# First layer round of a graph network: gathers during the clears, table stores on ScalarE, first loads in front of the clears

**Profiler page.** One profiled execution on the slowest core, in us unless ns is written; L12 is line 12 of the kernel. 1 busy time (PEld: TensorE's weight loads), 2 busy tenths in 40 slices (PEclk: granted clock), 3 DMA queues, 4 the chain that ended last, 5 costly groups with the idle time before them and its releaser, 6 DMA issues. The chain is left out here.

```text
span 7386.4 us, 157168 instructions
## 1 busy us (share of the span) xinstructions
PE 6334.9 (86%) x49135; PEld 3554.4 (48%) x49135; DVE 6398.1 (87%) x9424; ACT 2938.5 (40%) x4203; POOL 5423.0 (73%) x5636
## 2 busy tenths in 40 slices
PE   2999999999799999999789999999967777777776
PEld 2555555555455555555445555555534444444444
DVE  5899999999599999999779999999977888888886
ACT  2333333334234333343334333433324554545453
POOL 3777777777677777777677777777767777777774
PEclk9999999999799999999889999999968888888886
DMA  9344444444244444444334444444423444444442
GB/s 360 93 116 117 117 113 117 119 113 114 57 115 120 113 116 119 115 112 119 93 77 117 116 119 115 113 118 116 116 67 114 133 133 133 134 132 134 129 134 85
DMA packets 1183261, 885.54 MB, mean 120 GB/s; under 512 B 803667, under 2 KB 956310, under 8 KB 1182806
## 3 DMA queue, kind: packets, MB, share of 16 engines
q1 hardware_dynamic: 747782, 381.93, 18.8%
q0 software_dynamic: 180848, 191.17, 12.3%
q10 hardware_dynamic: 254304, 308.44, 11.9%
HBM read 506.58 MB, written 374.35 MB: 119 GB/s over the span
## 5 line engine op out<-in xcount | busy, mean ns | idle before, releaser
L700 POOL DMA_INDIRECT G<-table,idx x5232 | 4997.5, 955 | 1617.8 <-issue 1611.1
L1026 PE MATMUL psN<-oh,pieces 128*64 128x512 bf16 x36456 | 4227.1, 389 | 31.2 <-DVE big L1525 15.8
L1337 DVE TENSOR_SCALAR oh<-away 128x1026 bf16<-128x1026 int16 (+1 forms) x5765 | 3234.5, 623 | 124.8 <-PE psN L1026 35.4
L1026 PEld LDWEIGHTS psN<-oh,pieces 128*64 128x64 bf16 x36456 | 2068.9, 112 | 1953.7 <-issue 209.3
L819 ACT ACTIVATE psN<-pre 128x512 f32<-128x512 f32 x588 | 353.8, 602 | 2757.4 <-DVE pre L1378 2665.8
L1384 DVE TENSOR_TENSOR_SCAN sT<-keep,sT,psN 128x512 f32<-128x512 uint8 x588 | 747.4, 1271 | 51.2 <-ACT psN L819 47.4
L1369 DVE TENSOR_TENSOR_SCAN afill<-keep,afill,psV 128x512 f32<-128x512 uint8 x588 | 747.8, 1272 | 21.4 <-PE psV L1049 16.8
L807 ACT ACTIVATE oh<-apart 128x1026 bf16<-128x1026 bf16 x613 | 650.8, 1062 | 279.0 <-PE psB L1026 156.2
L803 ACT ACTIVATE apart<-away,lane_minus 128x1026 bf16<-128x1026 int16 x613 | 696.2, 1136 | 73.2 <-DVE away L1329 69.0
L1057 PE MATMUL psB<-At,wc 32*128 32x512 f32 x984 | 366.7, 684 | 327.7 <-DMA At<-attr 246.2
L1035 PE MATMUL psS<-ident,sT 128*128 128x128 f32 x2364 | 414.5, 301 | 133.8 <-DVE sT L1384 133.8
(11 more groups left out here) (155 smaller groups left out, 4240.3 us busy)
## 6 DMA issues: line engine op xcount, KB each, us to landing
V<-start_rows SPq DMA_DIRECT2D x1176, 128.0 KB
sums<-So ACTq DMA_DIRECT2D x1176, 128.0 KB
numden<-So ACTq DMA_DIRECT2D x392, 256.0 KB
G<-table,idx POOLq DMA_INDIRECT x5232
near<-layer_rows SPq DMA_DIRECT2D x103, 513.0 KB
start_rows<-So SPq DMA_DIRECT2D x32, 1617.0 KB, 13.8
maxima<-big ACTq DMA_DIRECT2D x196, 256.0 KB
keep<-keep_d SPq DMA_DIRECT2D x198, 192.0 KB
```

What stands on the lines that cost most here:

```text
L700: pool.indirect_dma_start(out=G[:, g, k, h, :], out_offset=None, in_=table, in_offset=bass.IndirectOffsetOnAxis(ap=idx[:, q, c + 2 * k + h ...
L1026: ins = pe.matmul(bank[D * h:D * h + D, :], pieces[:, a, s, :], oh[:, n, h, 0:UE], start=(bank is psD and a == 0 and s == 0), stop=False, ...
L1337: ts(hot_rows(oh_at(q, a), late), away_rows(q, late), float(a), None, ALU.is_equal).then_inc(oh_ready, 1)
```

**Old kernel.**

| what | us |
|---|---|
| median of 3 runs (lowest to highest) | 7389.1 (7384.2 to 7389.69) |
| the profiled execution's own time | 7388.43 |
| its span | 7386.4 |
| TensorE matmul busy | 6334.9 (86%) |
| VectorE busy | 6398.1 (87%) |
| ScalarE busy | 2938.5 (40%) |
| GpSimd busy | 5423.0 (73%) |
| GpSimd gathers of `G` from `table`, 5232 of 955 ns: busy, and idle before them | 4997.5, 1617.8 |
| software DMA queue (GpSimd's), share of 16 engines | 12.3% |

**Computes.**

```python
def L0(x, edge_index, edge_attr, msg_w, msg_b, upd_w, upd_b):   # N = 6250 nodes, D = 64, 16 edge features, 3 layers
    src, dst = edge_index                                       # 200000 edges, sorted by dst
    for l in range(3):
        m_in = jnp.concatenate([x[dst], x[src], edge_attr], axis=1)
        m = jax.nn.relu(m_in @ msg_w[l] + msg_b[l])
        agg = jax.ops.segment_sum(m, dst, num_segments=n)
        x = jax.nn.relu(jnp.concatenate([x, agg], axis=1) @ upd_w[l] + upd_b[l])
    return x
def L1(x, edge_index, W1, b1, W2, b2, t):
    msg = jax.nn.relu(x[src]) + EPS
    # softmax of msg * t over the edges of each dst, weighted sum of msg, + x
    h = jax.nn.relu(out @ W1 + b1)
    return h @ W2 + b2
h = jnp.maximum(_layernorm(x), 0.0);  x = x + L0(h, edge_index, edge_attr_16, ...)
h = jnp.maximum(_layernorm(x), 0.0);  x = x + L1(h, edge_index, ...)
```

**Change tried.** ScalarE, not SyncE, issues the stores of the table, in round one as soon as each group is ready. SyncE issues the first round's edge weights, indices, attributes, keep flags and sources in front of most of the clears; the edge weights and first attributes of later rounds are issued at the end of the round before. GpSimd waits for the row counts and the stored table, gathers two units, makes the seam sum, gathers three more units, and only then waits for the clears and scatters. The rest of the first turn's gathers follows the scatter. The first round is written out, the loop goes over rounds two and three. The diff is cut to what the text speaks of; blank lines are left out, and so are the definitions of the loads of indices, keep flags and sources, which only move up.

```diff
+EARLY_UNITS = 2
...
             sp.dma_start(b1_col[:, :], b1.rearrange("(p a) -> p a", a=1)).then_inc(mlp_loaded, 16)
             sp.dma_start(b2_all[:, :], b2.partition_broadcast(P)).then_inc(mlp_loaded, 16)
             sp.dma_start(t_col[:, :], t.partition_broadcast(P)).then_inc(mlp_loaded, 16)
+            def load_edge_weights(l):
+                for c in (0, 2 * ED):
+                    sp.dma_start(wc[c:c + ED, 0:D], msg_w[l, 2 * D:2 * D + ED, :]).then_inc(edge_weights_in, 16)
+                    sp.dma_start(wc[c + ED:c + 2 * ED, D:2 * D], msg_w[l, 2 * D:2 * D + ED, :]).then_inc(edge_weights_in, 16)
+            def load_attr(u, w, j, e):
+                x = j % LAYER_LAP
+                sp.wait_ge(b_ready, freed(w, 4 + x % 2))
+                sp.dma_start(At[attr_rows(x), e, :], attr_u[u]).then_inc(attr_ready[e], 16)
...
             sp.wait_ge(v_step, WEIGHTS_CLEAR)
             table_weights(0)
+            load_edge_weights(0)
+            load_layer_idx(0, 0)
+            load_layer_idx(1, 1)
+            for j in range(HEAD):
+                load_attr(j, j, j, 0)
             zeros = So[:, :, :].rearrange("p r f -> p (r f)")[:, 0:ZW].unsqueeze(1)
...
                              keep_d[h, 0:PAD].rearrange("(a e) -> a e", a=16)).then_inc(keep_padded, 16)
             sp.wait_ge(keep_padded, 32)
+            load_layer_near(0)
+            load_head_keep()
+            load_layer_keep(0, 0)
             sp.wait_ge(v_step, 1)
             sp.dma_start(bounds_d[0:1].rearrange("(a b) -> a b", a=1), zero_col[:, :]).then_inc(bounds_stored, 16)
             for q in range(EARLY_CLEARS, CLEARS):
                 clear(q)
             def load_idx(n, q):
                 sp.dma_start(idx[:, q, :], src_l[n]).then_inc(idx_ready[q], 16)
...
                 sp.wait_ge(tab_mult, l * NG + NG)
-                for c in (0, 2 * ED):
-                    sp.dma_start(wc[c:c + ED, 0:D], msg_w[l, 2 * D:2 * D + ED, :]).then_inc(edge_weights_in, 16)
-                    sp.dma_start(wc[c + ED:c + 2 * ED, D:2 * D], msg_w[l, 2 * D:2 * D + ED, :]).then_inc(edge_weights_in, 16)
                 sp.dma_start(wu[:, :], upd_w[l, :, :]).then_inc(upd_weights_in, 16)
                 sp.dma_start(ub_col[:, :], upd_b[bass.ds(l, 1), :].rearrange("a f -> f a")).then_inc(upd_weights_in, 16)
-                for g, (c0, n) in enumerate(GROUPS):
-                    sp.wait_ge(ab_ready, l * NG + g + 1)
-                    sp.dma_start(table_v[:, c0:c0 + n, :], ab[:, c0:c0 + n, D:2 * D]).then_inc(table_stored, 16)
                 if not isinstance(l, int):
+                    sp.wait_ge(ab_ready, l * NG + NG)
+                    sp.sem_inc(sp_turn, 1)
                     table_weights(l + 1)
-                def load_attr(u, w, j, e):
-                    x = j % LAYER_LAP
-                    sp.wait_ge(b_ready, freed(w, 4 + x % 2))
-                    sp.dma_start(At[attr_rows(x), e, :], attr_u[u]).then_inc(attr_ready[e], 16)
                 def load_starts(u, w, j):
...
                     for h in range(2):
                         sp.dma_start(V[:, j % 2, :, h, :], start_u[h, u]).then_inc(v_ready[j % 2], 16)
-                for j in range(HEAD):
-                    load_attr(j, l * UNITS + j, j, 0)
                 for n in range(1, HEAD + 1):
                     sp.wait_ge(away_ready, l * HOT_LAPS + n)
                     load_layer_near(n)
+                all_cleared(sp)
                 sp.wait_ge(seam_got, l * 16 + 16)
                 sp.dma_start(start_rows[HALF:HALF + 1, :], seam_row[0:1, :]).then_inc(seam_stored, 16)
                 sp.wait_ge(seam_stored, l * 16 + 16)
...
                 for r in range(2):
                     sp.wait_ge(s_stored[r], l * (16 * UNITS) + (16 * UNITS + 32))
+                if not isinstance(l, int):
+                    sp.sem_inc(sp_turn, 1)
+                    load_edge_weights(l + 1)
+                    for j in range(HEAD):
+                        load_attr(j, l * UNITS + (UNITS + j), j, 0)
                 sp.dma_start(seam_sum[:, :], sums[HALF - 1, :].partition_broadcast(P)).then_inc(seam_loaded, 16)
-            load_layer_idx(0, 0)
-            load_layer_idx(1, 1)
-            load_layer_near(0)
-            load_head_keep()
-            load_layer_keep(0, 0)
-            all_cleared(sp)
             with sp.Fori(0, LAYERS - 1) as l:
                 round_edges(l)
             round_edges(LAYERS - 1)
...
                 pool.indirect_dma_start(
                     out=row_slot(c), out_offset=None, in_=dst_rows,
                     in_offset=bass.IndirectOffsetOnAxis(ap=row_i[:, c:c + 1], axis=0)).then_inc(row_got[c % ROW_SLOTS], 16)
-            pool.wait_ge(seam_parts, 1)
-            pool.partition_all_reduce(seam_all[:, :], seam_part[:, :], P, bass.bass_isa.ReduceOp.add).then_inc(seam_reduced, 1)
-            pool.wait_ge(index_ready, 2)
-            all_cleared(pool)
             def fetch(w, back, loaded, q, g, c):
                 pool.wait_ge(idx_ready[q], loaded)
...
                 pool.indirect_dma_start(
                     out=seam_row[:, :], out_offset=None, in_=start_rows,
                     in_offset=bass.IndirectOffsetOnAxis(ap=seam_i[:, 0:1], axis=0)).then_inc(seam_got, 16)
-                pool.wait_ge(table_stored, l * (16 * NG) + 16 * NG)
-                pool.sem_inc(pool_turn, 1)
-                def layer_fetch(i, j):
-                    q = j // LAYER_LAP
-                    fetch(l * UNITS + i * LAYER_TURN + (j + HEAD), LAYER_TURN, (l * (LAYER_TURNS + 1 - q) + i) * 16 + 16, q,
-                          layer_slot(j), j % LAYER_LAP * 2 * K)
-                with pool.Fori(0, LAYER_TURNS) as i:
+            def fetch_turns(l, first):
+                with pool.Fori(first, LAYER_TURNS) as i:
                     for j in range(LAYER_TURN):
                         if not layer_dense(j):
-                            layer_fetch(i, j)
+                            layer_fetch(l, i, j)
                 for j in range(TAIL):
-                    layer_fetch(LAYER_TURNS, j)
+                    layer_fetch(l, LAYER_TURNS, j)
+            def take_sums(l):
                 for r in range(2):
                     pool.wait_ge(s_stored[r], l * (16 * UNITS) + (16 * UNITS + 32))
                 pool.sem_inc(pool_turn, 1)
...
                             out=nodes[:, c, D:2 * D], out_offset=None, in_=sums,
                             in_offset=bass.IndirectOffsetOnAxis(ap=end_i[:, c:c + 1], axis=0)).then_inc(agg_got[g], 16)
-            with pool.Fori(0, LAYERS - 1) as l:
-                round_edges(l)
-            round_edges(LAYERS - 1)
+            pool.wait_ge(row_counted, NT)
+            pool.wait_ge(table_stored, 16 * NG)
+            for j in range(EARLY_UNITS):
+                layer_fetch(0, 0, j)
+            pool.wait_ge(seam_parts, 1)
+            pool.partition_all_reduce(seam_all[:, :], seam_part[:, :], P, bass.bass_isa.ReduceOp.add).then_inc(seam_reduced, 1)
+            for j in range(EARLY_UNITS, LAYER_LAP - 1):
+                layer_fetch(0, 0, j)
+            pool.wait_ge(index_ready, 2)
+            all_cleared(pool)
+            scatter(0)
+            for j in range(LAYER_LAP, LAYER_TURN - 1):
+                layer_fetch(0, 0, j)
+            fetch_turns(0, 1)
+            take_sums(0)
+            with pool.Fori(1, LAYERS) as l:
+                scatter(l)
+                pool.wait_ge(table_stored, l * (16 * NG) + 16 * NG)
+                pool.sem_inc(pool_turn, 1)
+                fetch_turns(l, 0)
+                take_sums(l)
             pool.wait_ge(table_stored, 16 * NG * (LAYERS + 1))
             with pool.Fori(0, TURNS) as i:
                 for j in range(TURN):
...
                     act.wait_ge(used, base + g - 1)
                 nc.scalar.activation(tile(g)[0:rows, 0:n * P], bank[g % 2][0:rows, 0:n * P], ACT.Copy).then_inc(copied, 1)
+            def store_table(g):
+                c0, n = GROUPS[g]
+                act.dma_start(table_v[:, c0:c0 + n, :], ab[:, c0:c0 + n, D:2 * D]).then_inc(table_stored, 16)
             def store_slot(w, j):
                 act.wait_ge(s_stored[j % 2], (w - j) * 16 + 32 * (j // 2) + 32)
...
                                      accum_out=row_f[:, c:c + 1]).then_inc(rows_counted, 1)
             act.wait_ge(var_ready, 1)
             nc.scalar.activation(std[:, :], var[:, :], ACT.Sqrt).then_inc(std_ready, 1)
-            for g in range(NG):
-                columns(tab_turned, tab_copied, psN, table_columns, 0, g, tab_mult)
+            for s in range(NG + 2):
+                if s < NG:
+                    columns(tab_turned, tab_copied, psN, table_columns, 0, s, tab_mult)
+                if s >= 2:
+                    act.wait_ge(ab_ready, s - 1)
+                    store_table(s - 2)
             act.wait_ge(upto_ready, 1)
             act.dma_start(bounds_d[1:NP + 1].rearrange("(p c) -> p c", p=P), upto[:, :]).then_inc(bounds_stored, 16)
```

(23 more changed lines are left out.)

**Outcome.** About level: a run takes 0.21% more time than it did.

| | us |
|---|---|
| before, median of 20 runs (lowest to highest) | 7385.83 (7378.25 to 7392.39) |
| after, median of 20 runs (lowest to highest) | 7401.47 (7395.33 to 7407.01) |
| ratio after / before, 95% interval | 1.0021 (1.0014 to 1.0028) |
| span of the profiled execution, before / after | 7386.4 / 7402.3 |

The change made the kernel 15.6 us slower. The forecast was 7348 us.

What follows compares the result with a forecast made beforehand. GpSimd's gather issue was taken to bound each layer round; 40 gathers brought forward, about 50 us, less 6 us of later resumption gave net 44 us and 7348 us, range 7330 to 7374.

Steps and rivals of the forecast that it cites:

- GpSimd's gap in front of the scatter: GpSimd idle from 111 to 170 us in round one; five units, 40 gathers, about 50 us, were to fit there.
- the estimate that the table would be stored at 123 us: Round one: table stored at an estimated 123 us, so two units could be gathered before 143.
- their bytes (1.6 MB, 4 us at 413 GB/s): Table stores sharing full DMA engines with the clears in round one, charged 1.6 MB, 4 us.
- 44: Net gain forecast: 50 us of gathers brought forward, less 6 us because the gathers resume near 250 instead of 244.
- the 182 that was forecast: Round one: last clear expected to land near 182 us instead of 169, with GpSimd's five units gathered until about 173.
- The seam sum: GpSimd's sum over partitions, placed after two early units and before three more; no time of its own was charged.
- booked as given back: GpSimd's scatters no longer run against the table stores, which had stretched some to 4.31 us; about 7 us returned.
- GpSimd's gathers set the pace of the round: Layer round: GpSimd issues one gather per about 1.25 us, back to back, practically never waiting for a free buffer.
- TensorE can catch up: TensorE starts its loop 6 us later and must gain 1.6 us a lap, under the 2.4 us it waits.
- one way to a loss: Mid-round TensorE and VectorE cannot run faster, gather lead unused, clears' delay of 6 to 15 us shows, about 7400; slower 0.05.
- The clears' own delay: Stores, gathers and early loads share the DMA engines with round one's clears; last clear near 182 us instead of 169.

**Why the prediction was wrong.**

**The main cause.** The new stores of the table run on ScalarE against clears, with the DMA engines full at 411 GB/s. Three stores are issued in 0.4 us each; the last nine hold ScalarE for 9 us each on average, one for 16.2. The table lands at 177 us, when the clears are just over; the row counts end at 145 us instead of 119, and the bounds, from which the indices of the scatter are made and which go over ScalarE's queue behind the stores, come back at 179 instead of 133. GpSimd's gap in front of the scatter, in which five units (40 gathers) were to be gathered, stays empty for 66.35 us. With these stores alone put into the kernel before, it took 7400.94 us against 7386.59; with everything else of the change kept and only round one's stores moved to SyncE, between the clears, it took 7372.76. So the stores turn a gain of about 14 us into a loss of about 15.

**The step that failed** is the estimate that the table would be stored at 123 us; it was stored at 177. The prediction gives no working for the 123, which is 14 us behind the last group, made at 109 us. What it charged for the stores was their bytes (1.6 MB, 4 us at 413 GB/s) and not their pieces. A store is 512 pieces of 256 bytes, 32 on each of 16 DMA engines. While both queues had work, the engines moved one packet of the clears (6.1 KB) for one of the stores: 1735 and 1734 from 112 to 140 us, 0.26 us per pair on each engine. From 82 to 112 us, while GpSimd's row gathers had their share as well, it was 0.33 us. So the 32 pieces of a store took 10.5 us, later 8.3. An estimate from these two rates: the whole table, about 400 packets per engine, under way from about 70 us, needs until some 180 us; the clears were over at about 172, and the table landed at 177. With the clears' pieces cut to a third (nothing else changed), the longest issue of a store fell from 16.2 us to 5.2, and nine instead of three stores passed unhindered. The Trainium skill, "DMA: Bandwidth & Descriptors", section "Queues, rings and completion order", says that each DMA engine goes round the queues that have work, one packet at a time, a packet being about 9 to 17 descriptors. The equal counts here agree with the turns; they do not tell how many pieces pass in one turn, since the profile counts each piece as a packet. The same page's section "Issuing engines are not separate DMA queues" calls the time to initiate a DMA usually small beside the DMA itself. Here it grew to what the engines need to work off a whole store, and the measurement decides.

**That issuing can hold the engine** was not in the forecast at all. Before, SyncE issued all 13 stores in 8.31 us, but that was after the clears. On ScalarE the copy that feeds TensorE stands behind each store, so a held issue delays the table, the row counts and the bounds. Yet with the stores moved behind everything urgent on ScalarE (row counts back at 118.45 us) the time was 7401.44, because the table still landed at 177. Late indices in the old order of GpSimd and a late table in the new one each cost the same 14 to 15 us.

**Smaller terms.** Even with the table at 148 us (stores on SyncE) the gain was 13.8 us, not 44: 40 gathers from 148.05 take 49.9 us, the seam sum between them 6.5, a stall 8.3, so the scatter starts at 213 us instead of the 182 that was forecast. The seam sum (GpSimd's sum over the partitions) had been put at nothing. The stall had been booked as given back: three slow scatters of before (2.08, 4.31, 3.93 us) were put down to the table stores running beside them, for a return of about 7 us. But three slow issues (2.23, 5.01, 3.92 us) are there after the change too, where no store is running, and with ScalarE's stores alone put into the kernel before, the table was stored by about 180 and three scatters behind it, from 189 us, still took 2.16, 5.01 and 3.93. In all six kernels measured they stand at VectorE's four operations that split the table. In the changed kernel the loss of 13.8 us at the start of the round is then 7.3 us of later start (177.42 against 170.13 us) and 6.5 us of seam sum; the stall is in both kernels.

**What was right.** That GpSimd's gathers set the pace of the round. How much later GpSimd fetches the seam row, its last step before the gathers of the loop, less 49.9 us where the 40 gathers are already done, gives the measured differences of the changed kernel and of all four kernels of the experiments within 2 us. TensorE can catch up: it started its loop 58.8 us later and was 17.3 us behind at the end of the round, with VectorE 97% busy instead of 92% from 500 to 1000 us. The prediction named one way to a loss: that TensorE and VectorE could go no faster, so that the lead would go unused, at about 7400 us. The time measured, 7401, is that number by coincidence only; this mechanism did not happen. The clears' own delay, put at 13 us, bound nothing, since GpSimd came later still. Only the cutting of the clears into short pieces made them bind, at 225 us.

**What to carry to other kernels.**

Before a transfer is moved into a stretch where another queue fills the DMA engines, count its pieces per engine, not only its bytes, and price each at one piece of every other busy queue, here 0.26 to 0.33 us; and ask what stands behind the issuing instruction on its engine. A gap on an engine can be filled only if the data for it is there: check when the input of the moved work lands under the load of that stretch. For any other part of a change, look at when the pacing engine reaches the end of the stretch, here the fetch of the seam row, at 242.83 us before and 306.51 after, and subtract the work brought forward, here 49.9 us.

**What the runs showed of the hardware.**

- The issuing of a DMA is not a fixed 0.4 us. With the clears running, a fourth 128 KB store of 256-byte pieces took 3.06 us to issue and the nine that followed 9 us each on average, one 16.2; with short pieces in the clears the tenth was the first to be held, for 2.99 us, and the next ones up to 5.2. Both fit about three stores outstanding, an estimate: one is made every 3.9 us and worked off in some 10 or 5 us.
- The queues of the clears and of the stores went in turns, whatever the size of a piece: 1735 packets of 6.1 KB against 1734 of 250 bytes from 112 to 140 us, and 3706 against 3702 from 82 to 117 us with the clears in short pieces.
- With the clears in pieces of 2156 bytes all queues moved 306 GB/s, in pieces of 6468 bytes 402 GB/s (140 to 160 us), with the DMA engines full both times.
- The sum over partitions on GpSimd, directly behind gathers, came 6.0 to 6.2 us after them in all four kernels that have it there; alone it took 0.43 us, with no such gap before the next instruction. What fills the 6 us the trace doesn't say.
- GpSimd's issue of an indirect DMA is slow beside VectorE's split of the table. The timeline of the changed kernel:
```profile
209.01 2.23 POOL L704 DMA_INDIRECT G<-table,idx  x1 [0.30 <-issue]
209.37 1.81 DVE L1377 CAST pieces<-big 128x3136 bf16<-128x3136 f32 x1
211.22 3.42 DVE L1379 TENSOR_TENSOR nodes<-big,pieces 128x3136 f32<-128x3136 f32 x1
211.54 5.01 POOL L704 DMA_INDIRECT G<-table,idx  x1 [0.30 <-issue]
214.68 1.83 DVE L1381 CAST pieces<-nodes 128x3136 bf16<-128x3136 f32 x1
216.54 3.43 DVE L1383 TENSOR_TENSOR pieces<-nodes,pieces 128x3136 bf16<-128x3136 f32 x1
216.86 3.92 POOL L704 DMA_INDIRECT G<-table,idx  x1 [0.30 <-issue]
```
  The first two slow issues end within 0.1 us of the end of a cast, the third 0.8 us after the last operation. The Trainium skill, "SBUF — State Buffer", section "SBUF: two separate sides", says that VectorE in some modes locks GpSimd out of a shared port while it should write descriptors. The six traces agree: three such issues took 10.3 us together in the kernel before and 11.1 to 11.2 us in the other five, where three usual ones of 0.94 to 0.97 take less than 3. No run isolated it.
